# Twelve columns of the second half of the triangular inverses move to GpSimd

## The edit

GpSimd gets a new function, called after its last operation for the systems: it sets the diagonal of the second half and works columns 1 to 12 in place, with a scratch of its own. VectorE's generator for the second half waits for that and begins at column 13. It runs 4 steps of it ahead of the recurrence (14 before), and the other 32 lie three to a chunk in the first 11 chunks. ScalarE decays the state in 12 chunks (16 before), GpSimd in the other 28.

```diff
-AHEAD = 7
-SHARED = 16
+AHEAD = 2
+PARTED = 12
+SHARED = 12
...
+        prod2 = accf[:, 5120:5120 + QG * C * C // 4]
...
             weighted_decay(NC - 2)
             weighted_decay(NC - 1)
+
+            def first_columns():
+
+                XT = systems[1]
+                pool.wait_ge(S["l_in1"], 16 * QG)
+                pool.wait_ge(S["at_ok"], NC)
+                st.then(nc.gpsimd.memset(XT.rearrange("p q n i -> p q (n i)")[:, :, ::C + 1], 1.0))
+                for j in range(1, PARTED + 1):
+                    left = C - 1 - j
+                    pr = prod2[:, 0:QG * j * left].rearrange("p (q n i) -> p q n i", q=QG, n=j)
+                    st.then(nc.gpsimd.tensor_tensor(pr, XT[:, :, j, j + 1:C][:, :, None, :].to_broadcast([128, QG, j, left]),
+                                                    XT[:, :, 0:j, j][:, :, :, None].to_broadcast([128, QG, j, left]), ALU.mult))
+                    ins = nc.gpsimd.tensor_tensor(XT[:, :, 0:j, j + 1:C], XT[:, :, 0:j, j + 1:C], pr, ALU.add)
+                    if j < PARTED:
+                        st.then(ins)
+                    else:
+                        ins.then_inc(S["inv_p"], 1)
+
+            first_columns()
             pool.wait_ge(S["z_mm"], 4 * TT)
...
-                v.wait_ge(S[f"l_in{hf}"], 16 * QG)
-                steps.then(nc.vector.memset(XT.rearrange("p q n i -> p q (n i)")[:, :, ::C + 1], 1.0))
-                for j in range(1, C - 1):
+                if hf:
+                    v.wait_ge(S["inv_p"], 1)
+                    v.wait_ge(S["x_ok"], 1)
+                else:
+                    v.wait_ge(S["l_in0"], 16 * QG)
+                    steps.then(nc.vector.memset(XT.rearrange("p q n i -> p q (n i)")[:, :, ::C + 1], 1.0))
+                for j in range(PARTED + 1 if hf else 1, C - 1):
```

More of the change, by code:

```diff
@@ L244, in build @@
             "l_in0", "l_in1", "x_ok", "x_st", "x_in0", "x_in1", "kv_in0", "kv_in1", "a_in0", "a_in1", "kqs", "q_sum", "wgam_ok", *(f"{x}{hh}" for x in ("ks_mm", "qs_ok", "r_ok", "u_mm", "u_ok", "up_ok", "su_mm", "sd_ok", "s_ok", "o_mm") for hh in range(2)),
-            "o_ok0", "o_ok1", "g_st", "g_in", "cn_a", "cn_b", "core_ok", "cT_mm", "cT_ok", "out_mm", "out_ok", "out_st0", "zeros", "x1_st", "x1_in", "inv", "dve2", "bn_std", "bn_pre")}
+            "o_ok0", "o_ok1", "g_st", "g_in", "cn_a", "cn_b", "core_ok", "cT_mm", "cT_ok", "out_mm", "out_ok", "out_st0", "zeros", "inv_p", "x1_st", "x1_in", "inv", "dve2", "bn_std", "bn_pre")}
         landed = [sem(f"landed{k}") for k in range(PGN)]
```

## What the kernel has to compute

```python
x = x + gnn(layernorm(x), edge_index, edge_attr)   # gather, 2 matmuls, relu, segment sum, GRU, batch norm
h = layernorm(x)
q, k, v = l2norm(silu(h @ Wq)), l2norm(silu(h @ Wk)), silu(h @ Wv)
def step(S, x):                                    # e: 4 routed states, of each of 8 heads
    qt, kt, vt, bt, gt = x
    S = S * exp(gt)[..., None, None]
    kv = einsum('bhk,ebhkv->ebhv', kt, S)
    delta = (vt[None] - kv) * bt[..., None]
    S = S + kt[None, :, :, :, None] * delta[..., None, :]
    return S, einsum('bhk,ebhkv->ebhv', qt * scale, S)
core = einsum('ble,eblhv->blhv', w_full, scan(step))
x = x + (rmsnorm(core) * o_norm_weight * silu(h @ Wg)) @ Wo
```

## Where the time went without the edit

| what | before |
|---|---|
| median of the runs | 1290.73 us |
| TensorE matmul busy | 1176.3 us (91%) |
| VectorE busy | 840.7 us (65%) |
| ScalarE busy | 546.6 us (42%) |
| GpSimd busy | 518.7 us (40%) |
| 916 to 980 us: VectorE / GpSimd busy | 61.94 us / 0.00 us |
| store of a half of the inverses, issue to landing | 9.3 us |
| load of a block of the inverses, issue to landing | 2.1 us |

### One profiled run, no edit

One profiled execution on the slowest core, in us unless ns is written; L12 is line 12 of the kernel. 1 busy time (PEld: TensorE's weight loads), 2 busy tenths in 40 slices (PEclk: granted clock), 3 DMA queues, 4 the chain that ended last, 5 costly groups with the idle time before them and its releaser, 6 DMA issues.

```text
span 1292.1 us, 25555 instructions
## 1 busy us (share of the span) xinstructions
PE 1176.3 (91%) x8142; PEld 545.6 (42%) x8142; DVE 840.7 (65%) x1522; ACT 546.6 (42%) x1300; POOL 518.7 (40%) x663
## 2 busy tenths in 40 slices
PE   6899999999999979999999999996898666899978
PEld 3333333333333334444444564554443344555544
DVE  4556666666666630264545464489998999888876
ACT  1145545444555531122222225562214778855531
POOL 1277777777777730000000002289101222466620
PEclk9999999999999989999999979999999889999989
DMA  5388888888888853300000155168626722544421
GB/s 201 133 259 258 259 260 256 262 266 260 263 259 257 260 167 129 130 0 1 1 0 1 33 179 112 34 149 181 161 73 186 132 44 50 137 91 80 82 89 64
DMA packets 213498, 186.08 MB, mean 144 GB/s; under 512 B 146112, under 2 KB 171968, under 8 KB 213411
## 3 DMA queue, kind: packets, MB, share of 16 engines
q1 hardware_dynamic: 186050, 97.48, 27.4%
q0 software_dynamic: 25920, 84.96, 21.3%
q10 hardware_dynamic: 1440, 2.62, 0.5%
HBM read 153.12 MB, written 31.89 MB: 143 GB/s over the span
## 4 chain that ended last, share of the span: by engine, by line
PE 50%; DVE 16%; DMA 13%; issue 11%; POOL 4%; ACT 2%; DVEq 1%; POOLq 0%; SPq 0%; ACTq 0%
DMA arena<-P_scratch,arena 11%; PE psum L850 8%; PE psum L855 8%; DVE arena L1371 4%; PE psum L879 4%; POOL arena L433 3%; PE psum L1024 3%; PE psum L780 3%; PE psum L826 3%; PE psum L1085 3%; PE psum L755 3%; PE psum L1041 3%; PE psum L993 3%; DVE xt L1374 2%; PE psum L1010 2%
## 5 line engine op out<-in xcount | busy, mean ns | idle before, releaser
L433 POOL DMA_INDIRECT arena<-P_scratch,arena x324 | 309.8, 956 | 109.2 <-issue 90.7
L780 PE MATMUL psum<-arena 128*128 128x512 f32 x648 | 312.2, 619 | 19.0 <-DVE arena L1172 17.7
L1172 DVE TENSOR_TENSOR arena<-psum,arena 128x512 f32<-128x512 f32 x324 | 218.8, 690 | 146.6 <-DMA arena<-P_scratch,arena 123.4
L528 ACT ACTIVATE arena<-arena 128x512 f32<-128x512 f32 x324 | 202.2, 630 | 213.7 <-DVE arena L1172 203.5
L780 PEld LDWEIGHTS psum<-arena 128*128 128x128 f32 x648 | 114.7, 191 | 216.9 <-DVE arena L1172 116.5
L439 POOL MEMSET accT<- 128x5120 f32 x1 | 4.4, 4364 | 322.1 <-DMA arena<-GW_scratch 322.1
L879 PE MATMUL psum<-arena,hT 128*128 128x512 f32 x280 | 125.7, 608 | 3.8 <-ACT arena L652 3.8
L475 POOL TENSOR_TENSOR arena<-accT 128x128 f32<-128x128 f32 x80 | 37.2, 465 | 199.4 <-ACT accT L679 107.0
L850 PE MATMUL psum<-arena 128*128 128x512 f32 x240 | 108.0, 593 | 0.6 <-ACT arena L547 0.6
L855 PE MATMUL psum<-arena,hT 128*128 128x512 f32 x240 | 107.9, 592 | 0.0
L793 PE MATMUL psum<-arena 128*32 128x512 f32 x648 | 86.9, 608 | 2.9 <-ACT arena L528 2.9
(11 more groups left out here) (207 smaller groups left out, 1598.2 us busy)
## 6 DMA issues: line engine op xcount, KB each, us to landing
arena<-ea_T SPq DMA_DIRECT2D x27, 768.0 KB, 6.4
arena<-P_scratch,arena POOLq DMA_INDIRECT x324, 3.8
X_scratch<-xt SPq DMA_DIRECT2D x2, 2560.0 KB, 9.3
KV_scratch<-arena SPq DMA_DIRECT2D x20, 256.0 KB, 2.9
L_scratch<-arena SPq DMA_DIRECT2D x20, 256.0 KB, 3.7
A_scratch<-arena SPq DMA_DIRECT2D x20, 256.0 KB, 4.2
arena<-KV_scratch SPq DMA_DIRECT2D x80, 64.0 KB, 1.9
accT<-X_scratch SPq DMA_DIRECT2D x80, 64.0 KB, 2.1
```

What stands on the lines that cost most here:

```text
L433: nc.gpsimd.indirect_dma_start(pg[:, k % PGN, :], None, P_dram, bass.IndirectOffsetOnAxis(ap=srci[:, k:k + 1], axis=0)).then_inc(landed[k ...
L528: nc.scalar.activation(rl[:, k % RLN, :], pg[:, k % PGN, :], ACT.Relu).then_inc(S["relu_ok"], 1)
L780: nc.tensor.matmul(psum[:, k % RB, :], ea[:, k // LAST % 2, (k % LAST) * TP:(k % LAST + 1) * TP], a["w1e"], start=True, stop=True).then_in ...
L1172: nc.vector.tensor_tensor(pg[:, slot, :], psum[:, k % RB, :], pg[:, slot, :], ALU.add)\
```

## A guess before measuring

The first half's chain of 60 VectorE steps was taken to set the recurrence's start, and chunks carrying VectorE steps its pace. A start about 24 us later less 15 us saved gave +9 us: 1300 us, range 1287 to 1311 us.

## Timing with the edit

The edit cost 1.1% of the run time.

The kernel takes 1307.64 us after the change (median of 4 runs, 1303.55 to 1308.23) against 1290.82 us before (4 runs): a ratio of 1.011, 95% interval 1.0082 to 1.0139, so about 1.1% slower. The profiled execution took 1303.55 us, with a span of 1301.7 us.

What follows compares the result with a forecast made beforehand.

Steps and rivals of the forecast that it cites:

- the two engines take turns: First half of the inverses: VectorE operations reading two SBUF tensors lose time beside GpSimd, 421 ns alone, 652 ns beside it.
- The size of that cost: First half of the inverses: GpSimd's 17,680 elements at 1.5 ns each move the recurrence's start by about 24 us.
- The saving: Recurrence: 32 steps in 11 chunks instead of 46 in 15.3; about 4.7 chunks fall to 5.0 us, 15 us saved.
- the ten fewer steps ahead of the recurrence save nothing: Between first half and recurrence: store and load through DRAM still fill the 11.4 us, so no time is saved.
- GpSimd finishes in time: Second half of the inverses: GpSimd should finish its columns before VectorE needs them.
- The way to the other side: First half: engines share SBUF with little loss, ending near 980 us, kernel 1276 us; faster by over 1% given 0.12.

## Looking back

### Why the prediction was right, and which term was too small

The main cause of the measured outcome: GpSimd's 24 operations and VectorE's steps on the first half of the inverses take turns on SBUF. VectorE's first half stretched from 63.7 to 93.5 us, the recurrence waits for it, and its start moved by 29 us, counted from the start of the first half; the 15 us that the change saves later don't pay for it. With GpSimd's operations added alone the kernel took 1324.75 us against 1291.92 for the kernel before on the same chip; with them left out of the changed kernel it took 1277.41 us. The forecast was 1300 us and the measured median is 1307.64 us: the direction and the mechanism were right, the size of the loss was not. The interval of the ratio, 1.0082 to 1.0139, reaches to both sides of 1% slower; a time within 1% had been given the larger chance (0.50 against 0.38).

- **That the two engines take turns** was read from a VectorE operation with two inputs in SBUF (128x256), which lasted 421 ns alone and 652 ns on average beside GpSimd. It held for all of the overlap: a 128x1200 step went from 1.41 to 3.0 to 3.2 us, and the instructions of the two engines start one for one. VectorE operations with one input in SBUF and one in PSUM were not touched: all forty of 128x256 in the building of the systems took 402 to 423 ns, while GpSimd was busy beside most of them. The Trainium skill says this in SBUF — State Buffer, "Who interferes with whom": a VectorE instruction with two SBUF inputs contends with a GpSimd instruction that reads SBUF, because its second input comes through an interface that both share. The traces agree, with the numbers above.
- **The size of that cost** is the step that was mis-sized. It was taken as 1.5 ns for each of GpSimd's 17,680 elements, from the means of two of its operations (128x512 in 1042 ns, 128x128 in 465 ns), less 2 us for gaps, and so 24 us in the start of the recurrence. The first half lost 29.8 us, 1.69 ns per element, and nothing was hidden in gaps. These 5.8 us are most of the 7.6 between forecast and median. The two rows were of different operations, and such a slope also holds the difference of their fixed parts. Another 128x128 operation of GpSimd took 392 ns at its shortest, and (1042 - 392) / 384 gives 1.69 ns; that pair was picked after the result and is of two operations too, so it shows how much the choice of rows moves the slope, not why the first pair was low.
- **The saving** was put at 15 us: 32 steps in 11 chunks instead of 46 in 15.3, the chunks freed falling from 8.2 to 5.0 us. First solve to last update went from 244.0 to 228.7 us, 15.3 us less, and with GpSimd's operations left out the medians moved by 14.5 us. That term was right.
- **That the ten fewer steps ahead of the recurrence save nothing** held: from the end of the first half to the first product with the inverses it took 13.5 us before and 13.0 after, since the way of the inverses through DRAM fills that time either way.
- **That GpSimd finishes in time** held: it was done at 982.4 us, and VectorE began on its columns at 1006.2 us.
- **The way to the other side**, little loss where the engines overlap, would have given 1276 us. The kernel without GpSimd's operations took 1277.41 us, so about 14.5 us is what the change would be worth if they cost nothing.

Not settled: the stretches of the two traces explain 13.4 of the 16.8 us between the medians. The profiled execution of the changed kernel was the shortest of its four (1303.55 us, the others 1307.28 to 1308.23), with a mean granted TensorE clock of 0.962 against 0.956 to 0.959; which stretch took the other 4 us isn't in a trace. With GpSimd's operations added alone it was alike: 1322.14 us profiled, 1324.62 to 1325.23 otherwise. One candidate stands in two other traces. With GpSimd's operations of six columns added, and with copies in their place, TensorE paused once for 3.96 and 3.75 us in the third chunk, and the recurrence took 246.7 and 246.6 us, against 244.0 before. Nothing in the traces released these pauses, and whether the unprofiled executions of the changed kernel have one isn't shown.

### What to carry to other kernels

An idle GpSimd is not free help for VectorE: where VectorE's operations read two tensors of SBUF and set the end of a stage, each element of a two-input operation on GpSimd put 1.7 ns onto that stage here, more than VectorE needs for the element itself (1.41 us for 1200, 1.2 ns). VectorE operations that read PSUM beside one tensor of SBUF did not slow down. In the building of the systems, with GpSimd busy for 55 of the 60 us from 845 to 905, those of 128x256 took no longer than alone:

```profile
L1345 DVE TENSOR_TENSOR arena<-accT,psum 128x256 f32<-128x256 f32 x32 | 13.4, 418 | 1.1 <-DMA A_scratch<-arena 0.8 <-issue 0.3
```

So the places to try are beside such operations, or where VectorE has slack; no run here moved the work there. Before moving work, look for one VectorE shape that appears both beside GpSimd and alone: it tells whether the two engines hold each other up. Then size the loss by the elements that GpSimd works, not by its instructions.

### What the runs showed of the hardware that was not expected

- The turns are strict, an instruction at a time, and cost both sides: for the whole overlap one VectorE step started for each GpSimd operation, and GpSimd's 24 operations spread from 920.8 to 982.4 us. Those of 128x540 took 2.0 to 2.1 us there; one of 128x512, also with two inputs in SBUF, took 1.04 us in the recurrence. The Trainium skill (SBUF — State Buffer, "Who interferes with whom") calls the contention an exclusive lock; the one-for-one order agrees with that.
- A copy on GpSimd (one input) took 0.65 ns per element from VectorE, a product or sum of two inputs 1.70 ns, more than double. Whether the second input or the other operation makes the difference was not run apart.
- TensorE's slow clock at the start of the recurrence did not lengthen it. With GpSimd's operations added alone, TensorE was idle for 31.6 us ahead of it and had a mean granted clock of 0.71 in its first 40 us, against 0.87 in the kernel before; the recurrence took 243.8 us against 244.0. In the changed kernel and the one without GpSimd's operations these clocks were 0.76 and 0.87, and the recurrences took 228.7 and 228.4 us. VectorE was busy for 35 to 36 of these 40 us in all four, which fits that it sets the pace there. Of TensorE's two levels, 1.2 and 2.4 GHz, the changed kernel had the lower at the start of the recurrence, after its idle time (granted clock 0.50 from 1012.2 to 1018.5 us): sixteen products of 64x256 took 1.11 us there, and 0.66 us at the higher one. The kernel before, with 2.6 us of idle time, did its first sixteen in 0.67 us, and was at the lower level as well by 994 us, where sixteen took 1.10.
